# Attention on one core: a ring of two PSUM banks for the maxima and of four for the scores, in place of three and three

### What does this kernel compute?

```python
x = x + layernorm(attention(layernorm(x)))      # x: 2 x 2048 x 1024, float32
x = x + layernorm(ffn(layernorm(x)))            # base product, top 2 of 8 experts, LoRA of rank 16

# attention, 32 query heads of 32, 8 groups of keys and values
q, k = rope(q), rope(k)
scores = einsum('bqhd,bkhd->bhqk', q, k) / 32
scores = where(mask, scores, finfo.min)         # causal, local in 16 blocks of 64, plus every 8th block
probs = softmax(scores)
ctx = einsum('bhqk,bkhd->bqhd', probs, v)
out = ctx @ w_dense.T + b_dense
```

### Which lines change?

The third maxima bank is given to the scores. `free_ring` makes a chunk or a row wait for the item two before it instead of three, and a score tile waits for the exponents of the tile four before it instead of three. The eight banks stay in use, and no instruction's shape or order is changed.

```diff
-        ps_m = [context.ps_d[:, 0:512], context.ps_d[:, 512:1024], ps("ps_m2")[:]]
-        ps_s = [ps(f"ps_s{i}") for i in range(3)]
+        ps_m = [context.ps_d[:, 0:512], context.ps_d[:, 512:1024]]
+        ps_s = [ps(f"ps_s{i}") for i in range(4)]
         ps_o, ps_sum = ps("ps_o"), ps("ps_sum")
...
         def free_ring(eng, i):
 
-            if i >= 3:
-                what, w, c = items[i - 3]
+            if i >= 2:
+                what, w, c = items[i - 2]
                 if what == "chunk":
                     eng.wait_ge(reduced, CHUNK0[w] + c + 1)
...
-                chunk_matmuls(pe, ps_m[number["chunk", w, c] % 3], qp[w % 4], kp[gi % 2], w, c).then_inc(chunk_done, 1)
+                chunk_matmuls(pe, ps_m[number["chunk", w, c] % 2], qp[w % 4], kp[gi % 2], w, c).then_inc(chunk_done, 1)
...
-                if tile >= 3:
-
-                    pe.wait_ge(exp_done, tile - 2)
+                if tile >= 4:
+
+                    pe.wait_ge(exp_done, tile - 3)
                 for key, start, mid, end, at in pieces:
-                    mm = pe.matmul(ps_s[tile % 3][:, at:at + end - start], kp[w // UPB % 2][0:3 * HD + 1, key * P:(key + 1) * P],
+                    mm = pe.matmul(ps_s[tile % 4][:, at:at + end - start], kp[w // UPB % 2][0:3 * HD + 1, key * P:(key + 1) * P],
```

More of the change, by code:

```diff
@@ L1180, in row @@
                     act.wait_ge(row_in[w % 2], w // 2 * 16)
-                act.activation(max_row[w % 2][:], ps_m[number["row", w, 0] % 3][0:QPG * TPG, 0:P], ACT.Copy
+                act.activation(max_row[w % 2][:], ps_m[number["row", w, 0] % 2][0:QPG * TPG, 0:P], ACT.Copy
                                ).then_inc(row_done, 1)
@@ L1215, in exponents @@
                 cols = slice(pieces[-1][4], TG)
-                act.activation(probs[gs % 4][:, h, cols], ps_s[tile % 3][:, cols], ACT.Exp).then_inc(exp_done, 1)
+                act.activation(probs[gs % 4][:, h, cols], ps_s[tile % 4][:, cols], ACT.Exp).then_inc(exp_done, 1)
             for h in range(QPG):
@@ L1240, in maxima @@
             def maxima(w, c):
-                lead.reduce_chunk(dve, ps_m[number["chunk", w, c] % 3], w, c)
+                lead.reduce_chunk(dve, ps_m[number["chunk", w, c] % 2], w, c)
             for what, w, c in items:
@@ L1268, in turn_row @@
                 free_ring(pe, number["row", w, 0])
-                pe.transpose(ps_m[number["row", w, 0] % 3][0:QPG * TPG, 0:P], neg_max[w % 2][:], lead.ident[:]
+                pe.transpose(ps_m[number["row", w, 0] % 2][0:QPG * TPG, 0:P], neg_max[w % 2][:], lead.ident[:]
                              ).then_inc(rowt_done, 1)
```

### What did one profiled run look like?

The page is one execution under the profiler, slowest core; times in us unless marked ns, Lnnn a source line. Parts: engine busy times, 40 slices in busy tenths (PEclk is TensorE's granted clock), DMA queues, the critical chain, the costliest instruction groups (busy, mean ns, idle before and its releaser), DMA issues. The chain is left out here.

```text
span 3146.3 us, 50817 instructions
## 1 busy us (share of the span) xinstructions
PE 3055.4 (97%) x18656; PEld 2160.8 (69%) x18656; DVE 2024.4 (64%) x4894; ACT 1330.4 (42%) x2535; POOL 1703.4 (54%) x1043
## 2 busy tenths in 40 slices
PE   6999999999999999999999999999789999999997
PEld 5888888655555555555555555555479999999996
DVE  7766775677666666667666676766145555555554
ACT  3222222256666666666666666666411111111111
POOL 2222222268878888888888888888522222222221
PEclk9999999999999999999999999999899999999998
DMA  5333333413222232123222232121253232222221
GB/s 183 123 114 123 120 131 106 117 37 78 69 52 60 70 83 66 32 77 76 68 63 51 70 83 59 42 75 46 72 201 80 78 80 79 80 80 79 79 79 41
DMA packets 214040, 259.92 MB, mean 83 GB/s; under 512 B 48160, under 2 KB 131616, under 8 KB 213792
## 3 DMA queue, kind: packets, MB, share of 16 engines
q1 hardware_dynamic: 213792, 256.68, 28.5%
HBM read 165.85 MB, written 90.24 MB: 81 GB/s over the span
## 5 line engine op out<-in xcount | busy, mean ns | idle before, releaser
L1216 ACT ACTIVATE probs<-ps_s 128x512 f32<-128x512 f32 (+2 forms) x1856 | 945.2, 577 | 502.0 <-PE ps_s L1282 471.6
L1156 POOL TENSOR_TENSOR total<-total,probs 128x2048 f32<-128x2048 f32 (+6 forms) x288 | 811.2, 2817 | 27.0 <-POOL total L1156 2.7
L1282 PE MATMUL ps_s<-qp,kp 97*128 97x512 f32 (+3 forms) x2368 | 757.5, 364 | 6.8 <-ACT probs L1216 3.2
L1282 PEld LDWEIGHTS ps_s<-qp,kp 97*128 97x128 f32 x2368 | 425.5, 190 | 283.6 <-ACT probs L1216 147.2
L233 DVE CUSTOM_DVE_ANT_0 masked<-ps_d,mask_diag 128x512 bf16<-128x512 f32 (+3 forms) x667 | 422.1, 638 | 171.9 <-PE ps_d L142 171.1
L1302 PE MATMUL ps_o<-probs,v_a 128*32 128x512 f32 (+7 forms) x4736 | 472.9, 491 | 12.2 <-POOL probs L1124 6.1
L142 PE MATMUL ps_d<-kp,qp 96*128 96x512 f32 (+3 forms) x1178 | 461.6, 395 | 1.8
L237 DVE TENSOR_REDUCE part_max<-ps_d 128x1 f32<-128x512 f32 (+2 forms) x511 | 318.8, 624 | 155.8 <-PE ps_d L142 153.4
L1510 POOL TENSOR_TENSOR rstd<-var_eps,minus_half_f 128x1 f32<-128x1 f32 x96 | 53.0, 552 | 551.4 <-DVE var_eps L1582 551.4
L495 POOL TENSOR_TENSOR swapped<-swapped,cos_sin 128x512 f32<-128x512 f32 x80 | 126.9, 1587 | 351.2 <-DVE swapped L599 351.2
L1142 POOL TENSOR_TENSOR total<-probs 128x1536 f32<-128x1536 f32 (+1 forms) x64 | 275.8, 4309 | 23.7 <-ACT probs L1216 15.6
(11 more groups left out here) (144 smaller groups left out, 5225.0 us busy)
## 6 DMA issues: line engine op xcount, KB each, us to landing
qp<-q_hi SPq DMA_DIRECT2D x128, 256.0 KB, 3.9
xin<-x_dram SPq DMA_DIRECT2D x32, 512.0 KB, 4.0
q_hi<-hi SPq DMA_DIRECT2D x64, 256.0 KB, 2.0
q_lo<-lo SPq DMA_DIRECT2D x64, 256.0 KB, 2.3
qp<-q_lo SPq DMA_DIRECT2D x64, 256.0 KB, 4.5
o_all<-o_sb SPq DMA_DIRECT2D x64, 256.0 KB, 2.6
ctx_t<-o_all SPq DMA_DIRECT2D x32, 512.0 KB, 6.4
inv<-inv_sums SPq DMA_DIRECT2D x128, 128.0 KB, 6.0
```

What stands on the lines that cost most here:

```text
L1156: pool.tensor_tensor(into, into, probs[gs % 4][:, :, at:at + end - start], ALU.add).then_inc(added, 1)
L1216: act.activation(probs[gs % 4][:, h, cols], ps_s[tile % 3][:, cols], ACT.Exp).then_inc(exp_done, 1)
L1282: mm = pe.matmul(ps_s[tile % 3][:, at:at + end - start], kp[w // UPB % 2][0:3 * HD + 1, key * P:(key + 1) * P], qp[w % 4][0:3 * HD + 1, h, ...
```

### How fast was the old version?

| | before |
|---|---|
| measured time | 3149.42 us |
| profiled execution, its own time | 3148.12 us |
| its span | 3146.3 us |
| TensorE busy | 3055.4 us (97%) |
| VectorE busy | 2024.4 us (64%) |
| ScalarE busy | 1330.4 us (42%) |
| GpSimd busy | 1703.4 us (54%) |
| mean granted TensorE clock | 0.989 |

### Did it help?

Change in run time: +6.2%.

The changed kernel took 3344.85 us (median of 4 runs, 3341.72 to 3346.56), against 3149.06 us (4 runs, 3148.27 to 3150.53) for the kernel before: a ratio of 1.0623, with a 95% interval of 1.061 to 1.0635, or 195.8 us more. The profiled execution took 3346.56 us.

What follows compares the result with a forecast made beforehand. In-order TensorE was taken to set the attention's pace, held up when VectorE returns banks late. 464 phases at 0.42 us gave 195 us, less at most 7 for scores: 3149 + 188 = 3337, predicted as 3335 us, range 3265 to 3395.

Steps and rivals of the forecast that it cites:

- its sum: Whole kernel: 3149 us before, plus 195 us of attention waits less at most 7 for the scores, gives 3337 us.
- the main term: Attention: chunks waiting for the reduction two back hold up in-order TensorE, 0.42 us in each of 464 phases, 195 us.
- The fourth score bank returns little, at most 7 us: Attention scores: all score matmuls had 6.8 us of idle time before them, 3.2 us put down to the exponents.
- A bank can be written 0.15 us after its reduction: Maxima chunks: a chunk waiting for a reduction starts 0.15 us after it ends, read from the fifth chunk of before.
- 0.34, 0.47 and 0.78: Burst of five wide chunks: predicted lateness in us of the third, fourth and fifth chunk with two maxima banks.
- 0.42 us per phase on average, times 464: Attention phases: about 0.5 us average loss, estimated at 0.42 because narrow chunks are reduced sooner; 195 us in all.
- The products behind a burst hide nothing, they only let VectorE catch up: Attention products after each burst: they recover none of the burst's lost time, only let VectorE catch up before the next.
- The strongest case against the forecast: Attention: most reductions finish before TensorE needs the bank, fourth score bank returns hidden waits, about 3140 us; not slower 0.05 (0.03 faster, 0.02 within 0.2%).

### Why was the prediction right, and where it was off?

The main cause of the 195.8 us is that a chunk of maxima has to wait for the reduction two chunks back, and TensorE, which works in order, stands still behind it in almost every one of the 464 phases. The proof is the run in which the kernel before kept its three banks and only this wait was made stricter: 3346.1 us, against 3344.9 us with the whole change and 3148.4 us for before beside it.

- Forecast 3335 us (its sum gave 3337) in a range of 3265 to 3395, slower with a chance of 0.95; measured 3344.85 us. The direction and the mechanism of the main term held, and the size lay in the range. Some terms of the sum were off, and they partly cancelled.
- "The fourth score bank returns little, at most 7 us": held. With two banks for the maxima and only three for the scores the kernel took 3345.4 us, so the fourth bank is worth 0.6 us, which is within the spread of the runs.
- "A bank can be written 0.15 us after its reduction": mis-sized. It took 0.06 us in all three waits of the burst of five chunks looked at (a burst is the run of score and chunk matmuls between the products of two phases). The 0.15 had been read from a chunk of before whose bank had come free while the score matmul ahead of it was still streaming. Its weight load began 0.06 us after the reduction there too (1835.20, 1835.26); its matmul, at 1835.35, came at the usual 0.24 us behind the score matmul at 1835.11. A handover must be read where the engine really stood waiting.
- Hence in a burst of five wide chunks the third, fourth and fifth were late by 0.24, 0.37 and 0.58 us, not by 0.34, 0.47 and 0.78. Against that, the prediction took the burst to lose no more than its last chunk is late; it lost 0.67 us, as a matmul that has waited holds up the next instruction by some 0.1 us more.
- "0.42 us per phase on average, times 464": 0.406 us in the middle of the attention. Bursts of four chunks, the commonest, lost 0.39 us, those of five 0.65 and those of three 0.15. That it came out so close owes something to luck: the steps per chunk were too large, but the average had neither the 0.1 us behind each wait nor the 15 bursts of seven chunks with a row (a unit's transposed maxima) in front, which lost 0.92 us each, and the sum had no term for the clock.
- "The products behind a burst hide nothing, they only let VectorE catch up": held as far as the traces show. Against before, the bursts grew longer by 188 us in all and the products by 8 us.
- The sum took every wait of a burst as new, as if TensorE had hardly waited for a reduction before: nearly so. With the reductions halved the kernel with three banks fell from 3148.4 to 3126.4 us, so up to 22 us of such waits were already there, in bursts of five chunks or more; about 5 of them may be the clock, which was 0.83 instead of 0.70 between 600 and 640 us.
- Left out altogether: TensorE's clock. The granted clock from 640 to 680 us was 0.79, part of that stretch at the lower of the two levels (1.2 instead of 2.4 GHz), where it had been 1.00, and from 600 to 640 us 0.61 instead of 0.70; by these windows this cost about 12 us. With three banks and the stricter wait only from the 30th phase on, the clock from 640 us was 1.00 again and the kernel took 3318.3 us instead of 3346.1, though 30 phases of plain waits are worth only 12 us.

That the loss follows mainly the time that VectorE holds a bank, and not the number of waits, is shown by the run with two banks and reductions of half the columns: 3191.2 us, and chunks at most 0.09 us late in the same burst. It does not vanish: with three banks and the same halved reductions the kernel took 3126.4 us, 64.7 us less, where the distance with whole reductions was 195.8.

The sum is then: 433 phases from the 30th on at 0.40 us, 173 us; about 12 us of plain waits and about 12 us of lower clock before that. This makes 197 us, against 195.8 measured. The split of the first 30 phases is an estimate from the granted clocks; the clock alone was not held fixed in any run.

The strongest case against the forecast had been that the reductions are over before TensorE needs the bank. It fell because that is true only on the average: VectorE was busy for 69% of the time, but five chunks start within 2 us, and a reduction of 512 columns ends 1.2 us after its chunk starts (0.53 + 0.69 us).

### What carries over to other kernels?

The depth that a ring of buffers needs is set by the burst and not by the average load of its reader: divide the time from the start of a write to the end of its read (here 1.22 us, and 0.06 us for the handover) by the distance at which the writer issues (here 0.47 us), and expect an in-order writer to stall for the difference when the ring is shorter. Here that is 1.28 / 0.47 = 2.7, so three banks. It holds for short bursts alone: VectorE takes a chunk of 512 columns every 0.61 us and TensorE issues one every 0.47, so in a long burst the reader falls behind and three banks run out too, by 0.6 us in bursts of six chunks. Before a buffer is moved between two rings, try the stricter wait on the old buffers: this one line showed the whole loss. A ring whose waits cost 3 us has nothing to give back, so there is no trade in giving it a buffer.

### What was unexpected of the hardware?

- A change of waits alone moved the clock. The same instructions ran through the start of the attention at a granted clock of 0.79 (two banks), 0.66 (three banks, stricter wait) and 1.00 (before) between 640 and 680 us. In all three TensorE came out of a stretch with idle time, 32 us busy of 40; the two slower ones went on with dense short waits. Whether such waits also make the time less steady isn't shown: the three kernels with whole reductions and such waits from the start spread over 4.8, 6.5 and 3.4 us in four runs each, and the one without them in the first 30 phases over 0.5, but seven runs of the kernel before spread over 5.4 us.
- Later the same waits nearly left the clock alone: 1.00 from 800 to 2200 us, though a phase lost 0.41 us on average. The change's trace has one short dip in that stretch, 0.91 from 1730 to 1750 us. The Trainium skill's TensorE: Matmul & The Clock Gate (A second HAM failure mode: psum-queue depth-cycling) tells of a kernel whose clock went up and down because TensorE idled briefly while going round the PSUM banks. The start of the attention agrees with it: with three banks and the stricter wait the clock was 0.50, 0.97 and 0.66 in the three stretches of 10 us from 650 us on, where it was 1.00 before. The 1400 us from 800 us on don't, and there the measured 1.00 decides.
- A chunk that waited loads its weights at its own start (load and matmul both at 1988.06), and the next matmul starts 0.33 us later, where 0.23 to 0.24 us is the pace otherwise. By the Trainium skill's TensorE: Matmul & The Clock Gate (Step-by-step: what each phase is for), TensorE pulls weight loads ahead of matmuls that are under way. The trace of before agrees: the load for the chunk at 1834.88 began at 1834.66. Behind a semaphore that isn't there yet, the trace after shows no load ahead.
- VectorE starts the next reduction before the last one's record ends: it began at 1834.52, and the record before it ends at 1833.91 + 0.69 = 1834.60. So its pace on chunks of 512 columns is 0.61 us, but TensorE's waiting chunk started only 0.06 us behind the record's end (1988.00, 1988.06).
